# Rotary scores over 128 zero-padded rows, causal mask by a fused VectorE operation

**Profile.** How to read it: one execution, slowest core, us unless ns; L and a number is a source line. 1 busy time by engine, 2 the same in 40 slices (tenths; PEclk the granted TensorE clock), 3 DMA queues, 4 the chain that set the end, 5 groups by cost and what they waited for, 6 DMA issues and landing times.

```text
span 1293.2 us, 16564 instructions
## 1 busy us (share of the span) xinstructions
PE 1246.4 (96%) x6064; PEld 871.1 (67%) x6064; DVE 891.3 (69%) x865; ACT 753.7 (58%) x848; POOL 0.2 (0%) x4
## 2 busy tenths in 40 slices
PE   5988999979999999999999999999999999999998
PEld 3436577767667866686677668667766776677665
DVE  4213244464987498859866985888598759876984
ACT  1100333344776477657757783877577667756772
POOL 0000000000000000000000000000000000000000
PEclk9997999979999899999999999999999999999999
DMA  7506000243999499869987996899599969977990
GB/s 267 212 1 260 1 1 1 66 143 121 354 356 348 176 344 372 286 243 355 358 291 258 358 361 231 300 348 371 189 348 362 329 213 349 373 277 259 352 332 33
DMA packets 140667, 329.70 MB, mean 255 GB/s; under 512 B 15458, under 2 KB 34229, under 8 KB 139870
## 3 DMA queue, kind: packets, MB, share of 16 engines
q1 hardware_dynamic: 140638, 329.30, 71.0%
HBM read 328.24 MB, written 1.05 MB: 255 GB/s over the span
## 4 chain that ended last, share of the span: by engine, by line
PE 95%; DVE 2%; ACT 1%; DMA 1%; issue 1%; SPq 0%; ACTq 0%; DVEq 0%
PE ps L1128 18%; PE ps L1121 18%; PE ps L1132 9%; PE ps L1123 9%; PE ps L1138 7%; PE ps L1153 7%; PE ps L1060 3%; PE ps L1080 2%; PE ps L954 2%; PE ps L925 2%; PE ps L1161 1%; PE ps L1032 1%; PE ps L1092 1%; PE ps L1176 1%; PE ps L1000 1%; PE ps L1017 1%
## 5 line engine op out<-in xcount | busy, mean ns | idle before, releaser
L761 DVE TENSOR_TENSOR w_lo<-raw,w_hi 128x2048 fp32r<-128x2048 f32 x288 | 654.6, 2289 | 181.7 <-ACT w_hi L492 181.4
L492 ACT ACTIVATE w_hi<-raw 128x2048 fp32r<-128x2048 f32 x288 | 551.2, 1918 | 142.2 <-PE ps L1153 56.7
L1121 PE MATMUL ps<-w_hi,xs_hi 128*80 128x512 f32 x512 | 202.1, 395 | 1.7 <-DVE w_lo L761 1.2
L1121 PE MATMUL ps<-w_hi,xs_lo 128*80 128x512 f32 x512 | 200.7, 392 | 0.0
L1128 PE MATMUL ps<-w_hi,hid_hi 128*80 128x512 f32 x512 | 162.6, 399 | 0.0
L1128 PE MATMUL ps<-w_hi,hid_lo 128*80 128x512 f32 x512 | 159.7, 393 | 0.0
L1132 PE MATMUL ps<-w_lo,hid_hi 128*80 128x512 f32 x512 | 139.0, 393 | 0.0
L1123 PE MATMUL ps<-w_lo,xs_hi 128*80 128x512 f32 x512 | 138.4, 391 | 0.0
L1121 PEld LDWEIGHTS ps<-w_hi,xs_hi 128*80 128x80 f32 x512 | 75.6, 148 | 46.1 <-DVE w_lo L761 2.0
L1132 PEld LDWEIGHTS ps<-w_lo,hid_hi 128*80 128x80 f32 x512 | 75.7, 148 | 42.6
L1128 PEld LDWEIGHTS ps<-w_hi,hid_lo 128*80 128x80 f32 x512 | 75.7, 148 | 42.4
(11 more groups left out here) (223 smaller groups left out, 1255.3 us busy)
## 6 DMA issues: line engine op xcount, KB each, us to landing
raw<-in_L_ffn_w_dram SPq DMA_DIRECT2D x256, 1024.0 KB, 5.4
raw<-in_L_ffn_sw_dram SPq DMA_DIRECT2D x32, 1024.0 KB, 6.9
ring<-in_L_attn_Wout_dram SPq DMA_DIRECT2D x4, 2048.0 KB, 15.1
ring<-in_ctx_dram SPq DMA_DIRECT2D x2, 2048.0 KB, 9.2
ring<-in_L_attn_Wkvb_dram SPq DMA_DIRECT2D x1, 4096.0 KB, 25.0
ring<-in_L_attn_Wqb_dram SPq DMA_DIRECT2D x1, 3072.0 KB, 17.1
arena<-in_L_attn_Wkva_dram SPq DMA_DIRECT2D x1, 1280.0 KB, 16.1
x_sb<-in_x_dram SPq DMA_DIRECT2D x1, 1024.0 KB, 5.5
```

The source lines that it names most:

```text
L492: nc.scalar.activation(w_s[0][:, n % SPLIT, :], raw[:, n % RAW, :], ACT.Copy).then_inc(w_hi_done, 1)
L761: nc.vector.tensor_tensor(w_s[1][:, n % SPLIT, :], raw[:, n % RAW, :], w_s[0][:, n % SPLIT, :].bitcast(F32), ALU.subtract).then_inc(w_lo_d ...
L1121: mm(to, xs_s[part][:, 4 * x + c, :], hi[:, c, :], start=(x == 0 and c == 0 and part == 0), stop=False)
```

**Old kernel.**

| | before |
|---|---|
| median of 3 runs | 1292.0 us (1291.7 to 1292.52) |
| span of the profiled execution | 1293.2 us |
| PE busy | 1246.4 us (96%) |
| DVE busy | 891.3 us (69%) |
| ACT busy | 753.7 us (58%) |
| mean granted TensorE clock | 0.981 |

**Task.**

```python
x = x + xattn(layernorm(x), ctx_2048, mask)
x = x + attn(layernorm(x), Wqa, Wqb, Wkva, Wkvb, Wout)
x = x + ffn(layernorm(x), ...)

# attn: 16 heads, NOPE = 128, ROPE = 64, VDIM = 128, n = 256 tokens
q = (x @ Wqa @ Wqb).reshape(b, n, HEADS, 192).transpose(0, 2, 1, 3)
q_nope, q_pe = q[..., :128], q[..., 128:]
compressed, k_pe = (x @ Wkva)[..., :256], (x @ Wkva)[..., 256:]
k_nope, v = ...                       # from compressed @ Wkvb, per head
q_pe, k_pe = _rope(q_pe), _rope(k_pe) # one k_pe for all heads
scores = (q_nope @ k_nope.T + q_pe @ k_pe.T) * 192 ** -0.5
scores = where(causal, scores, finfo.min)
out = softmax(scores) @ v
return out.reshape(b, n, 2048) @ Wout
```

**Modification.** The rotary matmul contracts over all 128 rows: the queries of both heads of a pair are the stationary operand, and the keys stand in two copies, each with zeros in the half of the other head. The identity matmul that added the causal mask in PSUM is gone. VectorE's `tensor_tensor_reduce` reads the scores from PSUM, adds the mask, multiplies by -SCALE, writes the result to SBUF, and takes the row minimum in the same instruction; the exponential reads that result from SBUF with scale -1. The next head's scores wait for this instruction (`hmin_ready`) and no longer for the exponential (`hexp_ready`). Some small tiles move in SBUF.

```diff
-                    nc.scalar.activation(k_peT, ps[:, 7, 0:TOK], ACT.Copy).then_inc(kpeT_ready, 1)
+                    for u in range(2):
+                        rows = slice(ROPE * u, ROPE * u + ROPE)
+                        nc.scalar.activation(k_peT[rows, u, :], ps[rows, 7, 0:TOK], ACT.Copy).then_inc(kpeT_ready, 1)
...
-                    act.wait_ge(hmax_ready, g + 1)
-                    nc.scalar.activation(p_sb[:, g % 2, 0, :], ps[:, 5, 0:P], ACT.Exp, bias=s_bias[:, g % 2, 0:1],
-                                         scale=SCALE, accum_out=s_sum[:, g % 2, 0:1])
-                    nc.scalar.activation(p_sb[:, g % 2, 1:3, :], ps[:, 5, P:3 * P].rearrange("p (a k) -> p a k", a=2), ACT.Exp,
-                                         bias=s_bias[:, g % 2, 1:2], scale=SCALE, accum_out=s_sum[:, g % 2, 1:2])\
+                    act.wait_ge(hmin_ready, g + 1)
+                    nc.scalar.activation(p_sb[:, g % 2, 0, :], p_sb[:, g % 2, 0, :], ACT.Exp, bias=s_bias[:, g % 2, 0:1],
+                                         scale=-1.0, accum_out=s_sum[:, g % 2, 0:1])
+                    nc.scalar.activation(p_sb[:, g % 2, 1:3, :], p_sb[:, g % 2, 1:3, :], ACT.Exp,
+                                         bias=s_bias[:, g % 2, 1:2], scale=-1.0, accum_out=s_sum[:, g % 2, 1:2])\
                         .then_inc(hexp_ready, 1)
...
+            nc.vector.memset(k_peT[ROPE:2 * ROPE, 0, :], 0.0)
+            nc.vector.memset(k_peT[0:ROPE, 1, :], 0.0)
...
-                    nc.vector.tensor_reduce(s_max[:, g % 2, 0:1], ps[:, 5, 0:P], X, ALU.max)
-                    link(nc.vector.tensor_reduce(s_max[:, g % 2, 1:2], ps[:, 5, P:3 * P], X, ALU.max))
-                    nc.vector.tensor_scalar(s_bias[:, g % 2, :], s_max[:, g % 2, :], -SCALE, None, ALU.mult)\
-                        .then_inc(hmax_ready, 1)
+                    nc.vector.tensor_tensor_reduce(p_sb[:, g % 2, 0, :], ps[:, 5, 0:P], causal2[:, P:2 * P], -SCALE, 3e38,
+                                                   ALU.add, ALU.min, s_bias[:, g % 2, 0:1])
+                    nc.vector.tensor_tensor_reduce(p_sb[:, g % 2, 1:3, :].rearrange("p a k -> p (a k)"), ps[:, 5, P:3 * P],
+                                                   causal2[:, :], -SCALE, 3e38,
+                                                   ALU.add, ALU.min, s_bias[:, g % 2, 1:2]).then_inc(hmin_ready, 1)
...
                 if g >= 1:
-                    pe.wait_ge(hexp_ready, g)
-                r = slice(ROPE * (g % 2), ROPE * (g % 2) + ROPE)
+                    pe.wait_ge(hmin_ready, g)
                 for t in range(NT):
                     to, keys = ps[:, 5, t * P:(2 * t + 1) * P], (t + 1) * P
                     mm(to, qkT[:, g % 2, t * P:(t + 1) * P], qkT[:, g % 2, TOK:TOK + keys], start=True, stop=False)
-                    mm(to, q_peT[r, g // 2, t * P:(t + 1) * P], k_peT[r, 0:keys], start=False, stop=False)
-                    last = mm(ps[:, 5, 2 * t * P:(2 * t + 1) * P], identb[:, :], causalb[:, :], start=False, stop=True)
+                    last = mm(to, q_peT[:, g // 2, t * P:(t + 1) * P], k_peT[:, g % 2, 0:keys], start=False, stop=True)
                 last.then_inc(hs_ps, 1)
```

More of the change, by code:

```diff
@@ L99, in build @@
         sin = cst[:, C_SIN:C_SIN + NT * 32].rearrange("p (t i) -> p t i", t=NT)
-        identb = sb("identb", [P, P], BF16)
         upperb = sb("upperb", [P, P], BF16)
-        causalb = sb("causalb", [P, P], BF16)
+        causal2 = sb("causal2", [P, 2 * P])
         onesb = sb("onesb", [P, P], BF16)
-        onesf = sb("onesf", [P, P])
         gate_sb = sb("gate_sb", [P, NC, E])
@@ L136, in build @@
         inv_valid = sb("inv_valid", [P, NT])
-        s_max = sb("s_max", [P, 2, NT])
         s_bias = sb("s_bias", [P, 2, NT])
@@ L146, in build @@
         g_inv = sb("g_inv", [P, NT])
[L147 to L154, removed]
         early = ExitStack()
@@ L160, in build @@
         ring = sb_early("ring", [P, 8, TILE])
-        arena = sb_early("arena", [P, 10752])
+        arena = sb_early("arena", [P, 11008])
         projecting = ExitStack()
@@ L185, in build @@
         prob = part(2048, [NT, 2 * HALF])
+        onesf = part(6912, [P])
         probT = part(4096, [NT, 2 * KJ * P])
@@ L204, in build @@
         q_peT = part(3072, [H // 2, TOK])
-        k_rot = part(5120, [NT, 2, ROPE])
-        k_peT = part(5376, [TOK])
+        k_rot = part(10752, [NT, 2, ROPE])
+        k_peT = part(5120, [2, TOK])
         qkT = part(5632, [2, 2 * TOK])
@@ L221, in build @@
         raw = sb("raw", [P, RAW, HT])
+        probs = sb("probs", [P, NT, E])
+        top_v = sb("top_v", [P, NT, 8])
+        top_i = sb("top_i", [P, NT, 8], U32)
+        top_f = sb("top_f", [P, NT, 8])
+        onehot = sb("onehot", [P, NT, E, TOPK])
+        onehotb = sb("onehotb", [P, NT, E * TOPK], BF16)
+        far = sb("far", [P, NT, E * TOPK])
+        slot = sb("slot", [P, NT, E * TOPK])
         sel = sb("sel", [P, NT, E * SLOTS])
@@ L274, in build @@
         qk_ps, qk_ready = sem("qk_ps"), sem("qk_ready")
-        hs_ps, hmax_ready, hexp_ready, hp_ready = sem("hs_ps"), sem("hmax_ready"), sem("hexp_ready"), sem("hp_ready")
+        hs_ps, hmin_ready, hexp_ready, hp_ready = sem("hs_ps"), sem("hmin_ready"), sem("hexp_ready"), sem("hp_ready")
         pT_ps, pT_ready = sem("pT_ps"), sem("pT_ready")
@@ L585, in layernorm_drain @@
                                             scale, None, ALU.mult).then_inc(lnT_dve[n], 1)
-            nc.vector.memset(onesf[:, :], 1.0).then_inc(ones_set, 1)
+            nc.vector.memset(onesf, 1.0).then_inc(ones_set, 1)
             nc.vector.memset(onesb[:, :], 1.0).then_inc(ones_set, 1)
@@ L594, in _ @@
             dve.wait_ge(consts_in, 16)
-            nc.vector.tensor_copy(identb[:, :], ident).then_inc(constb_set, 1)
             nc.vector.tensor_copy(upperb[:, :], cst[:, C_UP:C_UP + P]).then_inc(constb_set, 1)
-            nc.vector.tensor_copy(causalb[:, :], cst[:, C_CAUS:C_CAUS + P]).then_inc(constb_set, 1)
+            nc.vector.memset(causal2[:, 0:P], 0.0)
+            nc.vector.tensor_copy(causal2[:, P:2 * P], cst[:, C_CAUS:C_CAUS + P])
             dve.wait_ge(any_ps, 1)
@@ L901, in _ @@
             mm(ps[0:1, 6, 0:NBLK], any_blk[:, :], cst[0:NBLK, C_BNO:C_BNO + NBLK], start=True, stop=True)
-            mm(ps[:, 6, 64:65], onesf[0:NBLK, :], any_blk[:, :], start=True, stop=True).then_inc(any_ps, 1)
+            mm(ps[:, 6, 64:65], onesf[0:NBLK], any_blk[:, :], start=True, stop=True).then_inc(any_ps, 1)
             layernorm_turn(0)
@@ L1009, in _ @@
             pe.wait_ge(v_ready, 2 * NT * 2)
-            pe.wait_ge(constb_set, 3)
+            pe.wait_ge(constb_set, 1)
             def head_project(g):
@@ L1067, in _ @@
                     turn_queries(1)
-                    pe.wait_ge(kpeT_ready, 1)
+                    pe.wait_ge(kpeT_ready, 2)
                     pe.wait_ge(qpeT_ready, NT)
```

**After the run.** The edit saved 0.95% of the run time.

The changed kernel takes 1282.54 us (median of 4 runs, 1281.46 to 1282.85), the kernel before beside it 1292.26 us. The ratio is 0.9905 with a 95% interval of 0.9877 to 0.9934. A second comparison, later, gave 1283.46 against 1293.79 us, ratio 0.9936 (0.9918 to 0.9953). The medians differ by 9.7 and 10.3 us, 0.8%; the intervals reach from 8.5 to 15.9 us and from 6.1 to 10.6 us.

A forecast was written before the change was run, and what follows sets the result against it. The prediction took TensorE to bound the head loop; mask, rotary and following-matmul savings sum to 0.77 us a head, 12.3 us over 16 heads, giving 1280 us with a range of 1277 to 1284.5 us.

The forecast's parts named there:

- The bound: Head loop: TensorE is the bound, busy 30.00 of 30 us between 200 and 230 us, the only engine in the wait chain.
- the 0.77 us: Head step of 7.54 us: time taken off TensorE per head, 12.3 us for 16 heads, none of it hidden.
- The split of the 0.77 us: Head step: 0.32 us from mask matmuls, 0.19 + 0.20 us from rotary matmuls, 0.06 us from the second plain score matmul.
- the fused operations: VectorE in the head loop: reductions of 292 and 414 ns become operations of about the same columns; the small scaling goes.
- The way to a slower kernel: Head loop: 2.5 us more per fused operation makes VectorE's step 8.4 us, time about 1306 us; chance of slower 0.03.
- The small work ahead of the loop: Ahead of the head loop: two memsets and one more small copy may give back some tenths of a microsecond.
- The gain should reach the end: After the head loop: experts' weights start loading when the last head is projected, so the 12.3 us should reach the end.
- The clock term: Gap behind the head loop: the clock falls to 0.60 there, which may shift by a microsecond either way.

**Why the prediction was right in the main, and where it was not.**

The prediction was 1280 us with a range of 1277 to 1284.5 us; the change took the kernel from 1292.26 to 1282.54 us. The main cause: TensorE's stream in the head loop no longer changes between 128-row and 64-row matmuls, which had cost it about 0.6 us of each 7.54 us step. The loop became 13.0 us shorter, and 2.3 us of that were given back among the experts, because the diff moves their tiles.

**The bound was named rightly.** The prediction took TensorE for the bound of the head loop. It filled the loop before the change (30.00 of 30 us) and still does, so what leaves its stream shortens the loop. The head step went from 7.54 to 6.77 us, the 0.77 us that the prediction had summed, and the whole loop from 124.23 to 111.21 us, 13.0 us where 12.3 were forecast. Most of the 0.7 us more is a wait in the first heads that the prediction left out: the second and third head's scores had waited for the exponential and their first matmuls were late or long, 0.57 us in all. With only the old wait for the exponential put back, the loop took 111.56 us, 0.35 us more.

**The split of the 0.77 us was wrong.** The prediction gave 0.32 us to the two mask matmuls, 0.39 us to the rotary ones and 0.06 us to the matmul behind the first mask, each as a cost of its own. The cause of the gain is that the matmuls no longer go back and forth between 128 and 64 rows. With the mask on VectorE and the 64-row rotary matmuls kept, the step was 7.50 us: taking the mask matmuls away alone gives 0.04 us. With the padded rotary matmuls and the mask matmuls kept it was 6.94 us: padding alone gives 0.60 us, and the mask costs 0.17 us once nothing stalls, 0.06 us in each mask matmul and 0.06 us in the plain matmuls behind the first. And with the mask on VectorE and the same 64-row matmuls in an order with two changes of row count instead of four, the step was 7.17 us, 0.33 us less. So four changes cost 0.73 us and two 0.40 us, 0.18 to 0.20 us each; in the kernel before, where a mask matmul took each change back to 128 rows, four cost some 0.6 us. Of the 0.16 us of a mask matmul 0.10 were the stall of going back to 128 rows; with the mask gone, the next 128-row instruction pays 0.15 to 0.20 us instead. The step that failed was reading the duration of a link in the chain of waits as the price of that instruction. The sum came out right because both parts were made together: no 64-row matmul was left that could hand a stall on. The prediction did not name this condition, so for either part alone it would have missed.

**VectorE was read rightly.** The prediction expected the fused operations to be about as long as the reductions. They took 291 and 419 ns, the reductions before 292 and 414 ns. With the accumulator reads now and the scaling before, it is 0.88 us a step both times. The way to a slower kernel, in which VectorE sets the step, needed 2.5 us more in each operation and was far off.

**The small work ahead of the loop was sized rightly.** The prediction allowed some tenths for two memsets and a copy. In traces with the same stretches at half clock ahead of the loop, it began at 148.79 us before and 148.80 us after, and in another such pair at 149.82 and 150.11 us.

**"The gain should reach the end" was the step that missed.** The loop became 13.0 us shorter, and the medians differ by 9.7 us, and by 10.3 us when both kernels were timed again (the intervals: 8.5 to 15.9 and 6.1 to 10.6 us). The diff also moves small tiles in SBUF, which the prediction passed over. A round of the experts (one of eight) took 122.35 us after and 122.07 us before, on the same instructions, 2.3 us over eight rounds. With the expert tiles back at their old addresses the round was 122.08 us and the changed kernel took 1278.91 us, 13.6 us less than before (interval 9.6 to 15.3), near the loop's gain. With only eight small tiles moved in the kernel before, which shifts the expert tiles, the round was 122.35 us there too. Both ways agree, so the 2.3 us are shown. What remains of the difference was not isolated. Two swings of the clock are of its size. A stretch of 3.4 us at half clock some 29 us before the end costs about 1.6 us (the last round and what follows took 1.86 us more with it, 0.28 us of that the slower round); it stands in six of seven traces with moved tiles and in none of three with the old addresses, so the addresses may play a part, which no run shows. And the stretches at half clock behind the loop, without the last 7 us, come to between 17 and 38 us in all from one execution to another.

**The clock term was put too narrowly.** The prediction allowed a microsecond either way for the gap behind the loop, where the clock falls. From the loop's end to the first gathered rows it took 39.35 us before and 37.83 us after, 1.5 us less, and 37.8 to 40.0 us over the other traces. So the total lay in the range partly by luck: 0.7 us more in the loop and 1.5 us less behind it stood against the 2.3 us of the rounds, and the prediction's sum had none of the three.

**What to carry to other kernels.**

Where a stream of 128-row matmuls is broken by 64-row ones, count the changes of row count, not the matmuls: pad the short ones with zeros, or put them side by side. A duration in a chain may hold the stall that the instruction ahead left; removing the instruction can hand the stall to the next one, so price a removal by what stands before and behind it. And when a change edits allocations, compare a stage that it doesn't touch, period by period, at full clock: a quarter of a percent in a long stage can eat a good part of a local gain (here 2.3 of 13.0 us).

**What the runs showed of the hardware that was not expected.**

- A change between 128 and 64 contracted rows cost 0.15 to 0.20 us of TensorE's time in each direction at full clock, in fp32, where no other small matmul stood between. The 64-row matmul itself cost what the 128-row one does: two in a row, over 128 and 256 columns, took 0.85 us, which is 0.22 + 0.43 us and one change of 0.20 us. The weight loader sat idle 0.33 us ahead of the loads for a 256-column 64-row matmul and for the matmul behind it. Where a small bf16 identity matmul took the change back to 128 rows, it was 0.16 us long, against 0.06 us between 128-row matmuls.
- Weight tiles moved by 704 bytes per partition (or by 736 or 1,216) made 128x512 matmuls take 388 to 397 ns, median 392, in place of a steady 389, and a round of the experts 0.28 us longer. Why these addresses are worse was not tried.
- TensorE fell to half clock (1.2 in place of 2.4 GHz) for some us amid full work in the expert stage, at different places in executions of the same kernel. In the second trace of the kernel before one such stretch of 6.8 us made the two rounds around it 124.08 and 123.27 us in place of 122.07, 3.2 us in all.
